# A split of context key weights placed two tiles later, and two context pieces placed one and two heads later

## The edit

Two changes of order; no work is added or taken out. In `self_projections`, ScalarE and VectorE split the context key weights (chunk 6) before tile 5 of chunk 4, not before tile 3. In `attention`, while batch 0 runs, the second context split of batch 1 moves from head 1 to head 2, and the first context key piece from head 1 to head 3, ahead of the third context split, which moves from head 2 to head 3.

```diff
@@ scalar engine, chunk(m, par, k, kind), for t in range(NTT) @@
-                        if m == NCH - 2 and t == 3 or m == NCH - 1 and t == 1:
+                        if m == NCH - 2 and t == 5 or m == NCH - 1 and t == 1:
                             weight(m + 2, par, k + 1)
@@ attention @@
-        pieces0 = {0: [("c", 0)], 1: [("c", 1), ("k", 0)], 2: [("c", 2)], **{h: pieces[h] for h in pieces if h > 2}}
+        pieces0 = {0: [("c", 0)], 2: [("c", 1)], 3: [("k", 0), ("c", 2)], **{h: pieces[h] for h in pieces if h > 3}}
```

## The computation

```
h  = layernorm(x)                                   # x: 8 batches x 112 tokens x 512
q, k, v   = h@wq (16 heads x 128), h@wk, h@wv       # 4 key and value heads x 128
kc, vc    = ctx@wk_ctx, ctx@wv_ctx                  # ctx: 8 x 375 x 512, 4 heads x 128
q, k      = rope(rms_norm(q)), rope(rms_norm(k));  kc = rms_norm(kc)
probs     = softmax(q @ [kc, k]^T * scale + causal mask)      # 112 x 487 for each head
x  = x + tanh(g0) * (probs @ [vc, v]) @ wo
x  = x + tanh(g1) * (top-2-of-8 expert FFN + shared FFN)(layernorm(x))
```

## Baseline

| what | value |
|---|---|
| median of 3 runs | 888.46 us (888.39 to 889.2) |
| profiled execution | 889.28 us, span 887.5 us |
| TensorE matmul busy | 846.9 us, 95% of the span |
| VectorE, ScalarE, GpSimd busy | 600.9, 491.6, 355.3 us |
| TensorE busy and granted clock, 115 to 120 us | 0.00 of 5.00 us, 1.00 |
| the same, 120 to 125 us | 1.45 of 5.00 us, 0.52 |
| the same, 170 to 175 us | 4.53 of 5.00 us, 1.00 |
| the same, 175 to 180 us | 1.38 of 5.00 us, 0.83 |

### One profiled run, no edit

One profiled execution on the slowest core, in us unless ns is written; L12 is line 12 of the kernel. 1 busy time (PEld: TensorE's weight loads), 2 busy tenths in 40 slices (PEclk: granted clock), 3 DMA queues, 4 the chain that ended last, 5 costly groups with the idle time before them and its releaser, 6 DMA issues. The chain is left out here.

```text
span 887.5 us, 13209 instructions
## 1 busy us (share of the span) xinstructions
PE 846.9 (95%) x4356; PEld 711.2 (80%) x4356; DVE 600.9 (68%) x1217; ACT 491.6 (55%) x1100; POOL 355.3 (40%) x419
## 2 busy tenths in 40 slices
PE   7999969799999999999999998999999999999998
PEld 5777748578888888888888887788789889999875
DVE  6565647476766677676777686643358599999955
ACT  4475424356566666665665676411141588888840
POOL 2377736553535353534534231000001365554333
PEclk9999989999999999999999999999999999999999
DMA  8235453512121312131310362753131535222325
GB/s 287 83 108 190 131 154 93 166 60 71 56 73 56 83 57 53 45 96 42 86 54 22 110 170 61 215 141 103 54 125 65 162 108 184 72 72 72 136 92 193
DMA packets 74915, 93.21 MB, mean 105 GB/s; under 512 B 32240, under 2 KB 47840, under 8 KB 73696
## 3 DMA queue, kind: packets, MB, share of 16 engines
q1 hardware_dynamic: 64992, 72.42, 26.8%
q0 software_dynamic: 8848, 18.11, 6.6%
q10 hardware_dynamic: 1008, 1.84, 0.5%
HBM read 102.63 MB, written 27.58 MB: 147 GB/s over the span
## 5 line engine op out<-in xcount | busy, mean ns | idle before, releaser
L947 POOL TENSOR_SCALAR probs<-probs,row_inv 112x487 f32<-112x487 f32 x128 | 86.6, 690 | 163.9 <-DVE row_inv L1080 163.9
L1015 ACT ACTIVATE probs<-bank,neg_bias,rq 112x487 f32<-112x487 f32 x128 | 97.0, 758 | 69.8 <-DVE neg_bias L1098 69.6
L1089 DVE CUSTOM_DVE_ANT_0 bank<-bank,mask 112x487 f32<-112x487 f32 x128 | 85.2, 666 | 6.4 <-PE bank L216 5.4
L214 PE MATMUL bank<-wctx_hi,ctx_t_hi 128*125 128x512 f32 x192 | 79.2, 412 | 9.3 <-DVE wctx_lo L550 8.6
L1070 DVE TENSOR_TENSOR p_t_lo<-bank,p_t_hi 125x448 fp32r<-125x448 f32 x128 | 79.1, 618 | 11.3 <-ACT p_t_hi L990 9.8
L990 ACT ACTIVATE p_t_hi<-bank 125x448 fp32r<-125x448 f32 x128 | 69.2, 541 | 20.2 <-PE bank L1187 20.2
L1187 PEld LDWEIGHTS bank<-ident,probs 112*125 112x125 f32 x512 | 72.3, 189 | 9.7 <-DVE q_t_lo L1066 4.5
L1187 PE MATMUL bank<-ident,probs 112*125 112x112 f32 x512 | 75.0, 273 | 4.1 <-DVE q_t_lo L1066 4.1
L215 PE MATMUL bank<-wctx_lo,ctx_t_hi 128*125 128x512 f32 x192 | 77.0, 401 | 0.0
L216 PE MATMUL bank<-wctx_hi,ctx_t_lo 128*125 128x512 f32 x192 | 76.5, 398 | 0.0
L1964 DVE TENSOR_TENSOR expert_up_lo<-expert_raw,expert_up_hi 128x1408 fp32r<-128x1408 f32 x42 | 67.9, 1616 | 4.1 <-ACT expert_up_hi L1745 4.1
(11 more groups left out here) (263 smaller groups left out, 2303.8 us busy)
## 6 DMA issues: line engine op xcount, KB each, us to landing
wraw<-in_wqkv SPq DMA_DIRECT2D x32, 256.0 KB, 4.2
q_roped<-q_out SPq DMA_DIRECT2D x28, 256.0 KB, 2.4
attn_t<-o_t SPq DMA_DIRECT2D x32, 224.0 KB, 2.6
q_tok<-q_roped SPq DMA_DIRECT2D x7, 896.0 KB, 5.7
expert_rows<-wo_raw SPq DMA_DIRECT2D x21, 256.0 KB, 2.0
ctx_raw<-in_ctxt SPq DMA_DIRECT2D x7, 750.0 KB, 4.5
shared_hidden<-attn_t SPq DMA_DIRECT2D x4, 1024.0 KB, 9.2
expert_raw<-attn_t SPq DMA_DIRECT2D x3, 1024.0 KB, 6.2
```

Source lines behind the costliest of these rows:

```text
L214: nc.tensor.matmul(out, wh, xh, start=start, stop=False)
L947: nc.gpsimd.tensor_scalar(p[:, 0:NKEY], p[:, 0:NKEY], ri[:, col:col + 1], 1.0, ALU.mult, ALU.mult).then_inc(normed, 1)
L1015: nc.scalar.activation(Pm[(g % 2) * REP + h][:, 0:NKEY], sbank[h % 2][0:L, 0:NKEY], ACT.Exp, bias=nb[:, col:col + 1], scale=c["rq"][:, bas ...
L1089: nc.vector.tensor_tensor_reduce(out=scores, in0=scores, in1=mask[:], scale=1.0, scalar=MASKED, op0=ALU.add, op1=ALU.max, accum_out=mx[:, ...
```

## Forecast, written ahead of the run

The prediction took TensorE to bound the kernel, busy for 846.9 of 887.5 us, so time could come only from its gaps. Its terms, 3.6 + 1.4 - 0.8 = 4.2 us saved, gave 884.2 us, range 882.8 to 886.5.

## On the chip

The kernel needs nearly the same time, 0.3% less.

The changed kernel takes 886.04 us (median of 11 runs, 884.75 to 887.43) against 888.57 us before (11 runs, 888.04 to 889.61). The ratio is 0.997 with a 95% interval of 0.996 to 0.9979: faster by 2.5 us, or 0.3%. The profiled execution took 885.75 us, with a span of 883.9 us. TensorE was busy for 845.7 us, from 846.9, so most of the 3.6 us that the span lost are TensorE's waits.

What follows compares the result with a forecast made beforehand.

Steps and rivals of the forecast that it cites:

- The first gap: TensorE's 8.59 us wait ahead of the context key projection, for the split weights; to stay within half a microsecond.
- The second gap: TensorE's 4.09 us wait at the first transposes of batch 0's probabilities, for the next queries' low part; to end 3.6 us earlier.
- The clock: TensorE's clock of 0.83 behind the 4.09 us wait should stay near full, returning about 1.4 us.
- GpSimd's new order: Key norm and context split come later, just ahead of head 2's second normalisation; 0.8 us off for a new short wait.
- The sum: Whole kernel: 3.6 us from the wait, plus 1.4 from the clock, less 0.8 for GpSimd, is 4.2 us saved.

## Looking back

### Why the prediction was right

The main cause is the place of the first context key piece of batch 1 on TensorE. Before, its projection held back the scores of head 2, the first link of a serial chain (mask, exponent, next head's mask, low part of the next queries) that releases the transposes of batch 0's probabilities. Two heads later it runs while TensorE waits for that chain. That wait fell from 4.09 to 0.76 us. With the attention pieces moved alone the kernel took 884.82 us against 889.2 us, ratio 0.9944 (0.9931 to 0.9957). With the pieces moved on every engine but TensorE, which projected at head 1 as before, the wait was 3.54 us again and the kernel took 888.89 us against 889.41 us, which is no difference.

- **The first gap was forecast to stay within half a microsecond.** Its mechanism held: TensorE waits for the split of the context key weights, the split waits for a load, and the load is issued behind the store of tile 2 wherever the split stands. With all four pieces of that load issued at tile 0, the wait fell from 9.22 to 2.67 us and the kernel took 878.47 us against 889.2 us. Its size came out at 9.22 us, from 8.59, a little over what was forecast. Whether the later split made it grow is open. Two more stores and two more loads are then issued behind the awaited piece, and from its issue to the split it took 5.20 us, not 4.52; with the loads of the context value weights held back to tile 6 it was 4.57 us. But in four profiles with the split at its old place this stretch took 4.52, 4.72, 5.15 and 5.35 us and TensorE waited 8.59 to 9.38 us, so a difference of half a microsecond between two profiles shows nothing of the cause.
- **The second gap was to give 3.6 us.** It gave 4.09 - 0.76 = 3.33 us. The chain's length of 4.5 us from mask to transposes was right (4.55 us), and so were the two things that held it back: with the projection alone left at head 1 the wait was 3.54 us, so 2.78 us came from the projection and 0.55 us from the key sum ahead of the mask. The forecast put the mask about 0.65 us behind the start of the scores; with nothing in between it came 171.51 - 170.64 = 0.87 us behind, which is most of the miss.
- **The clock was to give back 1.4 us.** From the start of the first transposes to the third matmul of the key projection behind them it is 181.67 - 178.62 = 3.05 us before and 178.19 - 176.06 = 2.13 us after. The stretch after holds a new wait of 0.20 us, which costs more than it lasts: the matmuls on either side of it start 0.59 and 0.33 us apart, where they start 0.22 and 0.24 us apart without a wait. So the clock gave 0.92 + 0.46 = 1.4 us, as forecast. The count behind the forecast was wrong: half rate lasted for the transposes and five matmuls, not nine, and nine at 0.2 us each would have cost more than 1.4 us, so that the size came out is partly luck. The Trainium skill, in "TensorE: Matmul & The Clock Gate", section "Part 1: The HAM clock gate", has an idle array at 1.2 GHz and a busy one at 2.4 GHz; the trace agrees, with matmuls of 512 columns 0.42 us apart behind the long wait and 0.23 us apart later.
- **GpSimd's new order was to cost 0.8 us.** It cost 0.7 us, on another step than the normalised probabilities: the second key norm came later, and TensorE's wait for `k_tok` grew from 0.67 to 1.38 us. With the two context splits left at their old heads that wait was 0.67 us again. The 0.46 us of the other new wait, for `v_tok_lo`, were in no term.
- **The sum was 4.2 us and the median moved 2.5 us.** The terms as measured are 3.33 + 1.38 - 0.46 - 0.71 = 3.54 us, and the attention stage is 3.61 us shorter in the trace, so nothing is missing there. With the attention pieces moved alone it is 3.48 us shorter, with the key piece alone 4.27 us, and with TensorE's projection left at head 1 0.27 us. The profiled span is 3.6 us shorter too. Why the median moved by only 2.5 us no trace shows; what lies outside the stage differs from profile to profile without any change of code. The changed kernel enters the stage at 164.92, 0.78 us later than the kernel before, but the four profiles with the weights split at the old place enter it at 164.14, 165.57, 165.81 and 166.19. From the stage's last matmuls to the end of the span it is 339.2 us before, 338.4 us with the full change and 336.8 us with the attention pieces alone, where the granted clock was 0.91, 0.91 and 1.00 from 640 to 660 us. The split at tile 5 may cost about 1 us: the full change, at a ratio of 0.997 (0.996 to 0.9979), gains less than its pieces alone, and the later split alone gave 890.18 us against 889.2 us, ratio 1.0007 (0.9998 to 1.0016). No trace shows where, and the first two were measured in separate comparisons, so this is open.

The forecast side, faster, and the range held, since the one term that carries the sum was read from the chain and the others were small. The median lies at the slow end of the range.

### What to carry to other kernels

When an engine waits late in a serial chain across engines, look at what stands ahead of the chain's first link on each of them: independent work belongs behind that link, where the wait is. Here that took 3.3 us off the wait. Moving the consumer of a load does not help while the load's issue sets the time; move the issue. And before half a microsecond in a wait for a load is given a cause, look how much that wait differs between profiles that run the same code up to it; here it was 0.8 us.

### What was not expected of the hardware

The lower clock need not show right behind the wait that brings it. With TensorE idle for 3.54 us up to 180.12 (the run with the projection left at head 1), its first transposes and the next matmul ran at full rate, and the clock fell only then:

```profile
180.12 0.69 PE L1187 MATMUL bank<-ident,probs 112*125 112x112 f32 x4 [3.54 <-DVE q_t_lo L1066]
180.58 0.45 PE L214 MATMUL bank<-k_t_hi,q_t_hi 128*112 128x488 f32 x1
...
182.27 0.63 PE L215 MATMUL bank<-wctx_lo,ctx_t_hi 128*125 128x512 f32 x1
```

The granted clock was 0.74 from 180 to 182 us and 0.50 from 182 to 184 us, while TensorE was busy. After the 4.09 us wait of the kernel before, the transposes at its end already took 1.18 us, against 0.69 us here. The length of the wait alone does not decide it: with the split alone moved, behind a wait of 4.08 us, the transposes took 0.76 us and the clock fell behind them, to 0.87 from 180 to 182 us and 0.50 from 182 to 184 us.

The same code behind the same wait can meet either level. Each of these kernels enters attention behind a wait of 2.23 us; with the full change the granted clock was 0.50 from 166 to 168 us, and with the context value weights loaded later it was 1.00, which put head 2's scores 4.16 instead of 5.72 us behind the entry. A difference of 1.6 us between two executions can come from that alone. The time from the issue of a 256 KB load to the start of what waits for it also varied with the code ahead of it and the transfers around it unchanged, from 4.52 to 5.35 us.
